# A chain of eight small network layers on 8 cores: bias row by a one-row transfer, V bias product ahead, group sums from accumulators, GpSimd rounding by tensor_scalar, second attention's minima by product

**Profiler page.** The page is one execution under the profiler, slowest core; times in us unless marked ns, Lnnn a source line. Parts: engine busy times, 40 slices in busy tenths (PEclk is TensorE's granted clock), DMA queues, the critical chain, the costliest instruction groups (busy, mean ns, idle before and its releaser), DMA issues.

```text
span 96.9 us, 1862 instructions; the slowest of 8 cores (95.5 to 96.9 us)
## 1 busy us (share of the span) xinstructions
PE 90.0 (93%) x665; PEld 77.5 (80%) x665; DVE 57.5 (59%) x195; ACT 46.6 (48%) x109; POOL 26.4 (27%) x52
## 2 busy tenths in 40 slices
PE   6699999989999985999999999999999999999980
PEld 3465888877654974868999998999999999898870
DVE  3303355359632395869375436765879798789830
ACT  0531101564454233624295558447787866750640
POOL 7570001999999993000000000023000000000000
PEclk9999999999999999999999999999999999999998
DMA  2989999970000000000000000000000000000001
GB/s 58 234 231 285 322 299 351 333 283 17 0 0 0 0 7 3 0 0 0 0 0 10 0 0 0 0 0 0 7 0 0 0 0 0 10 0 0 0 0 54
DMA packets 2234, 6.07 MB, mean 63 GB/s; under 512 B 401, under 2 KB 1202, under 8 KB 1970
## 3 DMA queue, kind: packets, MB, share of 16 engines
q1 hardware_dynamic: 1904, 5.77, 19.2%
q10 hardware_dynamic: 322, 0.19, 0.7%
HBM read 5.83 MB, written 0.13 MB: 61 GB/s over the span
## 4 chain that ended last, share of the span: by engine, by line
PE 82%; DVE 9%; DMA 3%; issue 2%; ACT 1%; DVEq 0%; ACTq 0%
PE PS L376 9%; PE PS L658 8%; PE PS L491 4%; PE PS L740 4%; PE PS L731 4%; PE PS L752 4%; DMA kqb<-dram_kqb 3%; PE PS L481 3%; PE PS L431 2%; PE PS L642 2%; PE PS L743 2%; PE PS L440 2%; PE PS L647 2%; PE PS L643 2%; PE PS L717 2%; PE PS L718 2%
## 5 line engine op out<-in xcount | busy, mean ns | idle before, releaser
L376 PE MATMUL PS<-zeros 128*128 128x128 f32 x104 | 15.4, 291 | 0.0
L376 PEld LDWEIGHTS PS<-zeros 128*128 128x128 f32 x104 | 13.9, 203 | 1.4 <-issue 1.3
L658 PE MATMUL PS<-w,hT 128*128 128x128 f32 x64 | 8.4, 278 | 0.0
L366 POOL TENSOR_TENSOR xs_hi<-xs,zeros 128x256 fp32r<-128x256 f32 x1 | 0.7, 726 | 27.5 <-DVE xs L1123 27.5
L658 PEld LDWEIGHTS PS<-w,hT 128*128 128x128 f32 x64 | 7.7, 191 | 0.5 <-issue 0.5
L1210 DVE SCALAR_TENSOR_TENSOR tok<-PS,comb,tok 128x128 f32<-128x128 f32 x16 | 4.9, 346 | 5.3 <-PE PS L658 5.3
L933 ACT ACTIVATE hT<-PS,in_b 128x256 f32<-128x256 f32 x16 | 6.6, 470 | 3.0 <-PE PS L658 2.9
L959 ACT ACTIVATE p<-PS,mn 128x256 f32<-128x256 f32 x16 | 6.7, 475 | 1.1 <-DVE mn L1231 0.6
L340 POOL TENSOR_TENSOR wfold<-wraw 128x1143 f32<-128x1143 f32 x3 | 6.3, 2086 | 0.0
L872 ACT ACTIVATE p<-PS 128x1024 f32<-128x1024 f32 x4 | 4.1, 1024 | 4.2 <-PE PS L481 4.2
L359 POOL TENSOR_TENSOR w_lo<-w,w_hi 128x256 fp32r<-128x256 f32 x8 | 5.9, 736 | 0.6
(11 more groups left out here) (265 smaller groups left out, 219.6 us busy)
## 6 DMA issues: line engine op xcount, KB each, us to landing
w<-dram_w SPq DMA_DIRECT2D x2, 1024.0 KB, 14.8
wraw<-dram_wv SPq DMA_DIRECT2D x1, 576.0 KB, 7.6
woT<-dram_wo SPq DMA_DIRECT2D x1, 576.0 KB, 9.0
wraw<-dram_wq SPq DMA_DIRECT2D x1, 576.0 KB, 9.8
wraw<-dram_wk SPq DMA_DIRECT2D x1, 576.0 KB, 11.6
wf1raw<-dram_wf SPq DMA_DIRECT2D x1, 256.0 KB, 15.0
wf<-dram_wf SPq DMA_DIRECT2D x1, 256.0 KB, 15.0
in_a<-dram_a SPq DMA_DIRECT2D x1, 208.0 KB, 3.1
```

The lines of the kernel that those rows point to most:

```text
L376: pe.matmul(PS[:, bank, 0:P], zeros[:, 0:P], zeros[:, 0:P], start=True, stop=True)
L658: i = pe.matmul(PS[:, bank, at:at + C], hT[:, e % 2, hc, P * c:P * c + P], w2[:, e, hc, :], start=(hc == 0), stop=(hc == HC - 1))
```

**Timings so far.**

| what | value |
|---|---|
| median of 3 runs | 98.72 us (98.63 to 98.95) |
| profiled execution, its own time | 98.94 us |
| its span, slowest core | 96.9 us (cores 95.5 to 96.9) |
| TensorE busy | 90.0 us, 93% |
| VectorE, ScalarE, GpSimd busy | 57.5, 46.6, 26.4 us |
| products of zeros (L376) | 104 passes, 15.4 us |
| rounding of w1 (L358), GpSimd | 8 x 727 ns |
| its rest (L359), GpSimd | 8 x 736 ns |
| chain that ended last | TensorE 82%, VectorE 9%, DMA 3%, issue 2%, ScalarE 1% |

**Task.**

```python
# L0: linear attention, M = 16
Q = wq @ x + bq; K = wk @ x + bk; V = wv @ x + bv      # (16|128) x 256
gate = max(x, -1) + mean(x, -1)
x1 = x + gamma * (softplus(Q).T @ (softplus(K) @ (gate * V).T) * norm).T
# L1: group norm, 32 groups of 4 channels, then attention with 8 heads of 16
xn = (x1 - mean_g) * rsqrt(var_g + 1e-5) * gn_gamma + gn_beta
x2 = x1 + w_proj @ attention(w_qkv @ xn + b_qkv) + b_proj
# then on 256 tokens of 128 features, a LayerNorm ahead of each of these:
x = x + attention(x; Wq, Wk, Wv)                       # one head of 128: L2
x = x + mixture_of_8_experts_top2(x)                   # L2 ffn
x = x + attention(x; 8 heads of 128)                   # L3
x = x + haar_ffn(x)                                    # L3 ffn
```

**Modification.**

- The tile kqb is set to zero by VectorE, and then only row 0 is loaded (128 bytes; before 128 equal rows, 16 KB).
- The product that puts b_v into the V bank is issued before the zero products that precede the projections, not after them.
- Group statistics: VectorE's residual add also writes its row sum (gtot), a product with the group matrix gives the group mean, and the product (x1 - mean) * x1 gives its row sum (gnu) for the variance. `bn_stats`, `bn_aggr` and the matrix gdev go; gn_gamma is multiplied into x1c. The group matrix holds 0.25 / T.
- GpSimd rounds w1 and xs with tensor_scalar (x 1.0 + 0.0) in the place of tensor_tensor (+ zeros), and waits for the first LayerNorm before it scales wf2.
- Second attention: TensorE also makes the transposed scores, adds the negated row extreme to them as a product, and the exponent is taken of the transposed scores. Transposes of p2, its two copies and the tile pt2 go.
- Counts of zero products: 5, 1, 6 around the group norm become 4, 3, 5; the 3 of the second attention become 1; the 3 before the third LayerNorm's transposes become 1.

```diff
@@ -140,8 +139,8 @@
         a8, x2, q2 = sb("a8", [P, C]), sb("x2", [P, T]), sb("q2", [P, T])
-        mn2 = sb("mn2", [P, NCH])
-        p2, pt2 = sb("p2", [P, NCH, T]), sb("pt2", [P, NCH, T])
+        mx2 = sb("mx2", [P, NCH], F32R)
+        p2 = sb("p2", [P, NCH, NCH, P])
         xm2 = sb("xm2", [P, NCH, C + 1])
...
@@ -330,7 +328,6 @@
-            pool.tensor_tensor(gdev[:, :], ident, gmat, ALU.subtract).then_inc(gdev_ready, 1)
...
@@ -355,15 +352,16 @@
             for e in range(E):
-                st.link(pool.tensor_tensor(w1_hi[:, e, :], w1[:, e, :], zeros[:, :], ALU.add))
+                st.link(pool.tensor_scalar(w1_hi[:, e, :], w1[:, e, :], 1.0, 0.0, ALU.mult, ALU.add))
                 pool.tensor_tensor(w1_lo[:, e, :], w1[:, e, :], w1_hi[:, e, :].bitcast(F32), ALU.subtract).then_inc(w1_split, 1)
+            pool.wait_ge(norm_done[0], NCH)
             pool.wait_ge(loaded["wf2"], 16)
             flat = xs[:, 1, :, :].rearrange("p c f -> p (c f)")
-            st.link(pool.tensor_tensor(xs_hi[:, :, :].rearrange("p c f -> p (c f)"), flat, zeros[:, :], ALU.add))
+            st.link(pool.tensor_scalar(xs_hi[:, :, :].rearrange("p c f -> p (c f)"), flat, 1.0, 0.0, ALU.mult, ALU.add))
             pool.tensor_tensor(xs_lo[:, :, :].rearrange("p c f -> p (c f)"), flat,
...
@@ -415,17 +413,18 @@
             i.then_inc(w0t_ready, 1)
-            keep_clock(5, GN_BANK)
-
-            pe.wait_ge(gdev_ready, 1)
-            pe.wait_ge(mean_done, 1)
-            pe.matmul(PS[:, GN_BANK, 0:1], gdev[:, :], mv[:, GN, 0, 0:1], start=True, stop=True).then_inc(gdev_mean_ready, 1)
-            pe.matmul(PS[:, GMEAN_BANK, 0:1], gmat, mv[:, GN, 0, 0:1], start=True, stop=True).then_inc(gmean_ready, 1)
-            keep_clock(1, V_BANK)
+            keep_clock(4, GN_BANK)
+
+            pe.wait_ge(x1_done, 1)
+            pe.matmul(PS[:, GMEAN_BANK, 0:1], gmat, gtot[:, :], start=True, stop=True).then_inc(gmean_ready, 1)
+            keep_clock(3, W0T_BANK)
             pe.wait_ge(gnu_done, 1)
                 pe.matmul(PS[:, bank, 1:2], gmat, gnu[:, :], start=True, stop=True).then_inc(gvar_ready, 1)
-            keep_clock(6, V_BANK)
+            pe.wait_ge(loaded["row"], 16)
+            pe.matmul(PS[:, V_BANK, 0:NCH * C], ones[0:1, :], row[:, R_BV1:R_BV1 + C].unsqueeze(1).to_broadcast([1, NCH, C]),
+                      start=True, stop=False)
+            keep_clock(5, W0T_BANK)
...
@@ -503,9 +502,6 @@
-            pe.wait_ge(loaded["row"], 16)
-            pe.matmul(PS[:, V_BANK, 0:NCH * C], ones[0:1, :], row[:, R_BV1:R_BV1 + C].unsqueeze(1).to_broadcast([1, NCH, C]),
-                      start=True, stop=False)
             pe.wait_ge(loaded["wqkv1"], 16)
...
@@ -602,21 +598,32 @@
             pe.wait_ge(q2_done, 1)
-            for c in range(NCH):
+            pe.wait_ge(tok_copied, 2)
+
+            def queries(c):
                 pe.matmul(PS[:, S2_BANK[c], 0:T], q2[:, P * c:P * c + P], x2[:, :], start=True, stop=True).then_inc(s2_ready, 1)
-            pe.wait_ge(tok_copied, 2)
-            keep_clock(3, PT2_BANK[0])
+            def keys(c):
+                for k in range(NCH):
+                    pe.matmul(PS[:, ST2_BANK[c], P * k:P * k + P], x2[:, P * k:P * k + P], q2[:, P * c:P * c + P], start=(k == 0), stop=False)
+
+            def over_max(c):
+                pe.wait_ge(max2_done, c + 1)
+                pe.matmul(PS[:, ST2_BANK[c], 0:T], mx2[:, c:c + 1].to_broadcast([P, P]),
+                          ident_r[:, :].unsqueeze(1).to_broadcast([P, NCH, P]), start=False, stop=True).then_inc(st2_ready, 1)
+
+            queries(0)
+            keys(0)
+            queries(1)
+            over_max(0)
+            keys(1)
+            over_max(1)
+            keep_clock(1, Q2_BANK)
+            pe.wait_ge(xm2_done, 1)
             for c in range(NCH):
                 for k in range(NCH):
-                    i = pe.transpose(PS[:, PT2_BANK[c], P * k:P * k + P], p2[:, c, P * k:P * k + P], ident)
-                i.then_inc(pt2_ready, 1)
-            pe.wait_ge(xm2_done, 1)
-            for c in range(NCH):
-                pe.wait_ge(pt2_copied[c], 1)
-                for k in range(NCH):
-                    i = pe.matmul(PS[:, OUT2_BANK[c], 0:C + 1], pt2[:, k, P * c:P * c + P], xm2[:, k, :], start=(k == 0), stop=(k == NCH - 1))
+                    i = pe.matmul(PS[:, OUT2_BANK[c], 0:C + 1], p2[:, c, k, :], xm2[:, k, :], start=(k == 0), stop=(k == NCH - 1))
                 i.then_inc(out2_ready, 1)
...
@@ -759,7 +766,7 @@
             i.then_inc(m_ready, 1)
-            keep_clock(3, CTX3_BANK[0])
+            keep_clock(1, CTX3_BANK[0])
...
@@ -818,7 +825,8 @@
             EXP_LN = "natural_log_exp_and_others"
-            act.dma_start(kqb[:, :], d["kqb"]).then_inc(loaded["kqb"], 16)
+            act.wait_ge(kqb_blank, 1)
+            act.dma_start(kqb[0:1, :], d["kqb"]).then_inc(loaded["kqb"], 16)
             act.dma_start(in_b[:, :], d["b"]).then_inc(loaded["b"], 16)
...
@@ -910,11 +918,8 @@
             for c in range(NCH):
-                act.wait_ge(min2_done, c + 1)
-                act.activation(p2[:, c, :], PS[:, S2_BANK[c], 0:T], ACT.Exp, scale=-1.0, bias=mn2[:, c:c + 1]).then_inc(exp2_done, 1)
-
-            act.wait_ge(pt2_ready, 1)
-            act.copy(pt2[:, :, 0:P], PS[:, PT2_BANK[0], 0:T].rearrange("p (k t) -> p k t", k=NCH)).then_inc(pt2_copied[0], 1)
+                act.wait_ge(st2_ready, c + 1)
+                act.activation(p2[:, c, :, :].rearrange("p k t -> p (k t)"), PS[:, ST2_BANK[c], 0:T], ACT.Exp, scale=-1.0).then_inc(exp2_done, 1)
...
@@ -1001,6 +1006,7 @@
+            dve.memset(kqb[:, :], 0.0).then_inc(kqb_blank, 1)
             dve.memset(sel0[:, :], 0.0).then_inc(dve_step, 1)
...
@@ -1032,27 +1038,25 @@
             dve.wait_ge(w0t_ready, 1)
-            dve.scalar_tensor_tensor(x1[:, :], PS[:, W0T_BANK, 0:T], gg[:, :], x_in, ALU.mult, ALU.add).then_inc(x1_done, 1)
+            dve.scalar_tensor_tensor(x1[:, :], PS[:, W0T_BANK, 0:T], gg[:, :], x_in, ALU.mult, ALU.add,
+                                     accum_out=gtot[:, :]).then_inc(x1_done, 1)
             dve.wait_ge(x1_done, 1)
-            st.link(dve.bn_stats(stat[:, GN, 0, :], x1[:, :]))
-            dve.bn_aggr(mv[:, GN, 0, :], stat[:, GN, 0, :]).then_inc(mean_done, 1)
-            dve.wait_ge(mean_done, 1)
-            dve.wait_ge(gdev_mean_ready, 1)
-            dev = PS[:, GN_BANK, 0:1]
-            dve.scalar_tensor_tensor(gnu[:, :], dev, dev, mv[:, GN, 0, 1:2], ALU.mult, ALU.add).then_inc(gnu_done, 1)
             dve.wait_ge(gmean_ready, 1)
-            dve.tensor_scalar(x1c[:, :], x1[:, :], PS[:, GMEAN_BANK, 0:1], None, ALU.subtract)
+            gmean = PS[:, GMEAN_BANK, 0:1]
+            dve.scalar_tensor_tensor(x1c[:, :], x1[:, :], gmean, x1[:, :], ALU.subtract, ALU.mult, accum_out=gnu[:, :]).then_inc(gnu_done, 1)
+            dve.wait_ge(gnu_done, 1)
+            dve.wait_ge(loaded["b"], 16)
+            dve.tensor_scalar(x1c[:, :], x1[:, :], gmean, bcol(B_GNG), ALU.subtract, ALU.mult)
             dve.wait_ge(gy0_done, 1)
-            dve.scalar_tensor_tensor(t2[:, GN, 0:1], y, y, t1[:, GN, 0:1], ALU.mult, ALU.mult)
-            st.link(dve.tensor_scalar(gy[:, :], y, bcol(B_GNG), None, ALU.mult))
-            st.link(dve.scalar_tensor_tensor(gsc[:, :], t2[:, GN, 0:1], 1.5, gy[:, :], ALU.add, ALU.mult))
+            st.link(dve.scalar_tensor_tensor(t2[:, GN, 0:1], y, y, t1[:, GN, 0:1], ALU.mult, ALU.mult))
+            st.link(dve.scalar_tensor_tensor(gsc[:, :], t2[:, GN, 0:1], 1.5, y, ALU.add, ALU.mult))
             dve.tensor_scalar(xn[:, :], x1c[:, :], gsc[:, :], bcol(B_GNB), ALU.mult, ALU.add).then_inc(xn_done, 1)
...
@@ -1150,10 +1154,8 @@
                 dve.wait_ge(s2_ready, c + 1)
-                dve.tensor_reduce(mn2[:, c:c + 1], PS[:, S2_BANK[c], 0:T], AX.X, ALU.min).then_inc(min2_done, 1)
+                dve.tensor_reduce(mx2[:, c:c + 1], PS[:, S2_BANK[c], 0:T], AX.X, ALU.min, negate=True).then_inc(max2_done, 1)
             rest_scores(1)
-            dve.wait_ge(pt2_ready, 2)
-            dve.tensor_copy(pt2[:, :, P:T], PS[:, PT2_BANK[1], 0:T].rearrange("p (k t) -> p k t", k=NCH)).then_inc(pt2_copied[1], 1)
             for c in range(NCH):
...
@@ -1332,9 +1334,9 @@
             col(f["L3_attn_bv"]), col(f["L2_attn_bv"]), rows(np.arange(E, 0, -1, dtype=np.float32)),
-            eye, (grp[:, None] == grp[None, :]) * 0.25], axis=1),
+            eye, (grp[:, None] == grp[None, :]) * (0.25 / T)], axis=1),
         "row": np.concatenate([bqkv[2 * C:], np.tile(f["L2_ffn_br"], NCH), f["L3_attn_bo"]])[None, :],
-        "kqb": rows(np.concatenate([f["L0_conv_bk"], f["L0_conv_bq"]])),
+        "kqb": np.concatenate([f["L0_conv_bk"], f["L0_conv_bq"]])[None, :],
         "vb": np.broadcast_to(np.concatenate([f["L0_conv_bv"], np.zeros(1, np.float32)])[None, :], (M0, C + 1)),
```

(20 more changed lines are left out.)

**Outcome.** Run time went down by 1.3%.

Over 20 runs each the kernel before took 98.81 us (98.42 to 99.21) and the changed one 97.97 us (96.64 to 98.82). The ratio is 0.9866, with an interval of 0.9839 to 0.9892. The change is faster, clear of the noise but by under 2%, a size at which the two kernels count as the same: 0.8 us between the medians (1.3 by the ratio) where 3.7 were forecast, and its runs differ by 2.2 us where those of before differ by 0.8. The ratio leaves out the longer runs, in which one core is far behind, and the profiled execution, 98.35 us, is one of those; since in that execution the length is the effect itself, both numbers are given.

What follows compares the result with a forecast made beforehand. TensorE, busy 93% of the span, was taken to bound the kernel. Five terms (0.8, 0.7, 1.4, 0.5, 0.4) summed to 3.8 us; less 0.1 held back for TensorE, 98.7 - 3.7 = 95.0 us, range 94.1 to 96.2.

Steps and rivals of the forecast that it cites:

- The start: First real product: one bias row should land by about 3.3 us despite its wait for a memset; 0.8 us gained.
- The strongest way to a slower end: GpSimd's tensor_scalar holds VectorE up through the first attention and the one-row transfer lands no sooner: 99.3 us; slower 0.02.
- The clock: TensorE's zero passes take 0.29 us early, 0.12 later; work moved forward may run at the slower rate: 0.1 us held back.
- Group normalisation: Fewer statistics steps about 0.25 us; zero block before projections 0.24, moved V bias product about 0.43: together 0.7 us.
- First LayerNorm: Two single-column VectorE steps and the centring no longer delayed by GpSimd, whose splits end 2.5 us earlier: 1.4 us gained.
- Second attention: Transposes and copies go, products for transposed scores and minimum come in; last value product at about 42.7 us: 0.5 us gained.
- Third LayerNorm: Four zero passes fewer, of 0.12 us each: 0.4 us gained.

**Why the prediction was wrong.**

The prediction said 95.0 us (94.1 to 96.2), a gain of 3.7. The direction was right; the time, 97.97 us against 98.81 before, lies outside. **The main cause: the transfer of the bias row waits for a memset, this puts off the issue of the next transfer on the same queue by 0.27 us (0.32 on some cores), and that one then lands late on some core.** This transfer is in_b, 159 KB, which holds among others the identity that TensorE needs for its first transpose. With the bias transfer put back to 128 rows without the wait and all else changed, the kernel took 96.1 us against 98.9 before; with that transfer part alone (memset, wait and one row) the kernel before took 100.8 us against 98.7.

- **The start (forecast 0.8 gained; this step failed).** The step read "One row should land by then even though it now waits for a memset". It priced the row and not what stands behind it. The median core did gain: its first product began at 3.45 us instead of 3.91 and VectorE's step that makes x1 at 11.07 instead of 11.76. But on the slowest core the row landed only at 4.09 us, in_b landed 7.9 us after its issue instead of at most 5.4 (at most 6.4 with the transfer put back), TensorE waited for it till 9.39 us, ran longer at the lower of its clock levels, and x1 began at 14.48 us where the latest of before was 12.46. The test separates delay from size: 128 rows with the wait kept took 98.15 us, one row without memset and wait 95.62 us (four executions each; one of the latter took 98.29 us, and why is open). So the row was a sound idea, and the wait in front of it was the loss. Before the change in_b was issued at 1.18 us and the 576 KB of the weights wv on the other queue at 1.64; after it, at 1.45 and 1.64. Only a small part of in_b was late: of its 16 completions on the slowest core 14 came by 5.04 us and the last two at 8.13 and 9.35, among the completions of wv (6.59 to 9.59 us). That the packets of wv and of what follows them are what holds back this last part is an inference from these times, and from the run with in_b issued first, where it landed within 3.9 us on all cores; what moved on the late share's engine meanwhile, no row shows. The Trainium skill, in "DMA: Bandwidth & Descriptors", section "Queues, rings and completion order", says that a transfer is split over up to 16 engines and that each engine takes turns between the queues that have work for it, a packet at a time. The trace agrees in that the 16 completions of one transfer come apart, by 1.0 us on a timely core and by 5.3 on the late one; no run here counts the turns.
- **Only one core was read.** The prediction did not ask when in_b lands, and read the start on the slowest core alone. The landings of in_b on the eight cores before (3.4 to 5.4 us) were there to be read: the latest came at 6.6 us, and the product that needs it began to load its weights at 7.8, so there were 1.2 us of slack, to be held on eight cores at once. The strongest way to a slower end did name the queue, but as a row that lands late, not as the transfer behind it.
- **The clock (0.1 held back; too small).** The core that waited for in_b also ran longer at 1.2 GHz: its first record of a granted clock of 1.00 is at 14.06 us, those of the other seven at 4.3 to 9.7. From the first transpose to x1 it needed 5.09 us, the others 3.5 to 4.4. In the trace of the transfer part alone the granted clock of the slowest core was 0.50 from 8 to 14 us, after 3.3 us without work.
- **Group normalisation (0.7), right in size.** From x1 to the first LayerNorm's centring, on core 1, 22.43 us became 21.61: 0.8. That stretch also holds GpSimd's faster rounding: with GpSimd's part put back it was 21.85 us, so about 0.25 of the 0.8 is GpSimd's and about 0.55 is left for the group normalisation and the products around it.
- **First LayerNorm (1.4), right in kind, measured 1.25.** Two VectorE steps on single columns went from 1.25 to 0.35 us once GpSimd's rounding (727 to about 400 ns) had ended and the scaling of wf2 waited. From the centring to the first transpose 2.64 us became 1.39; with GpSimd's part (the old rounding of w1, no wait for wf2) put back it was 2.65 us again on every core. The Trainium skill, in "SBUF — State Buffer", section "SBUF: two separate sides", says that a pair of ports is an exclusive lock between GpSimd and certain VectorE operations, those with two inputs in SBUF among them, and that whichever starts first has it for the whole instruction. The trace of the kernel before agrees: the two single-column steps, which have such inputs, ended at 36.49 and 37.07 us and GpSimd's instructions beside them at 36.47 and 37.06 (core 7). What the prediction did not see is a second effect: put back alone in the changed kernel with 128 bias rows and no wait, this part costs 2.9 us (98.97 against 96.11, the kernel before at 98.71 and 98.91 beside them), as two cores of the trace then fall to 1.2 GHz in the second attention. The parts are 1.25 us in this stretch, 0.25 ahead of it and 1.4 from the fall. So this part is worth more than its 1.4 us, by keeping a fall away that the prediction had no term for.
- **Second attention (0.5), mis-sized: 0.2.** From the first score product to the end of the last value product 3.84 us became 3.66. The second chunk's minimum can only be taken when its scores are there, behind the first chunk's transposed scores. So the product that adds this minimum began only 2.1 us after the first score product, and one block of zero passes and the eight value passes (1.13 us) stand behind it on TensorE.
- **Third LayerNorm (0.4), right:** from the last value product of the second attention to the end of the span 53.6 us became 53.3, on all cores (0.33 on core 1).
- **The sum.** Behind x1 the terms forecast were 3.0 us and 2.6 came, on every core. Ahead of it 0.7 was forecast; the median core gained 0.7, the slowest of eight lost 2.0 in the profiled executions. 3.0 and 0.7 against 2.6 and minus 1.9 (97.97 against 96.11, the two kernels that differ in the transfer alone) is the miss: 3.7 forecast, 0.7 by these terms, 0.8 measured between the medians.

**What to carry to other kernels.**

When a transfer is put behind a wait, look at what stands behind it on the same issuing queue: everything there is issued later too, and 0.2 to 0.3 us were enough here to lose 1.9 us on the slowest core. Where every core must arrive, read the landing of each early transfer on all the cores, and compare the latest with its use; a median gain is worth nothing if one core of eight loses. If a row needs the rest of its tile zero, have the product read the row alone (a contraction over one row) in place of a memset and a wait: here that was the difference between 97.97 and 95.62 us, though one of its four executions took 98.29.

**What the runs showed of the hardware.**

- The transfer in_b (159 KB), issued at 1.17 to 1.18 us, landed at latest 5.4, 6.4 and 5.7 us after its issue over the eight cores of three traces. Issued at 1.35 us (128 rows, with the wait) its latest was 6.7 us, and at 1.43 to 1.50 us (the change, and the transfer part alone) 7.9 and 7.5 us. These are single executions.
- The late part of such a landing is small: 15 of 16 completions by 4.61 us and the last at 8.02 (128 rows, with the wait), 14 by 5.04 us and the last at 9.35 (the change).
- 128 rows of 128 bytes landed 2.7 to 3.7 us after their issue. One row of 128 bytes, issued 0.2 us later behind the wait, landed at 4.1 us from the start of the span on the latest core, and the product that reads it began by 3.3 us on four others.
- TensorE fell to the lower clock level after a gap of 3.33 us (transfer part alone, first 14 us). With GpSimd's part put back it fell on two cores of eight after gaps of 1.63 and 1.67 us and not on the other six after gaps of 1.63 to 1.70; in the kernel before, after gaps of 1.43 to 1.51 us, it fell on none.
